# Interpolation fields of a deformable convolution: x hats once per band, spread by transfers, and y distances by one float32r broadcast per tap

**Profile.** How to read it: one execution, slowest core, us unless ns; L and a number is a source line. 1 busy time by engine, 2 the same in 40 slices (tenths; PEclk the granted TensorE clock), 3 DMA queues, 4 the chain that set the end, 5 groups by cost and what they waited for, 6 DMA issues and landing times.

```text
span 574.1 us, 7803 instructions; the slowest of 8 cores (571.2 to 574.1 us)
## 1 busy us (share of the span) xinstructions
PE 486.4 (85%) x2454; PEld 305.6 (53%) x2454; DVE 363.2 (63%) x815; ACT 346.9 (60%) x805; POOL 190.4 (33%) x404
## 2 busy tenths in 40 slices
PE   0499949999925798789999897999999999999990
PEld 0343314555514244457777674554676767877760
DVE  3402475798989688876766985454666666667504
ACT  1255501524431014998898985775998899999733
POOL 1000003666645068543652543031122343321000
PEclk9999968999966899899999998999999999999996
DMA  8766610514000000000000000000000002000003
GB/s 193 196 143 155 153 26 1 132 43 114 27 5 0 4 8 10 7 2 2 0 1 1 2 1 3 1 14 2 10 1 0 2 2 112 2 1 1 1 0 116
DMA packets 10405, 21.44 MB, mean 37 GB/s; under 512 B 3189, under 2 KB 5257, under 8 KB 10232
## 3 DMA queue, kind: packets, MB, share of 16 engines
q1 hardware_dynamic: 10360, 20.89, 14.1%
HBM read 5.27 MB, written 3.21 MB: 15 GB/s over the span
## 4 chain that ended last, share of the span: by engine, by line
PE 57%; ACT 15%; DVE 14%; issue 8%; SPq 3%; DMA 2%; POOL 1%; ACTq 0%; POOLq 0%; DVEq 0%
PE pair L1591 10%; PE pair L1602 8%; PE pair L1522 6%; PE pair L1575 6%; PE pair L1630 6%; ACT pair L993 5%; PE pair L1558 5%; PE pair L1559 4%; ACT S L997 3%; ACT sampled L971 3%; PE pair L1613 3%; PE pair L1494 2%; DVE S L1340 2%; DVE S L1330 2%; DMA x<-in_x 2%
## 5 line engine op out<-in xcount | busy, mean ns | idle before, releaser
L993 ACT ACTIVATE pair<-pair 121x560 f32<-121x560 f32 (+1 forms) x180 | 124.0, 689 | 35.2 <-PE pair L1630 34.9
L1330 DVE SCALAR_TENSOR_TENSOR S<-pair,S 121x280 f32<-121x280 f32 (+1 forms) x180 | 86.7, 482 | 74.2 <-ACT S L997 73.0
L1591 PE MATMUL pair<-S,gT 121*128 121x225 f32 (+3 forms) x416 | 132.0, 401 | 0.8 <-DVE S L1340 0.5
L1602 PE MATMUL pair<-sampled,def_w 128*128 128x280 f32 (+2 forms) x378 | 123.5, 415 | 0.7 <-ACT sampled L971 0.7
L1221 DVE SCALAR_TENSOR_TENSOR xp<-pair,gw,vp 128x448 f32<-128x448 f32 x119 | 78.3, 679 | 23.6 <-PE pair L1559 22.7
L971 ACT ACTIVATE sampled<-pair 128x225 f32<-128x225 f32 (+2 forms) x208 | 83.8, 404 | 15.4 <-PE pair L1591 14.3
L997 ACT ACTIVATE S<-pair 121x280 f32<-121x280 f32 (+1 forms) x180 | 78.7, 437 | 0.1
L1602 PEld LDWEIGHTS pair<-sampled,def_w 128*128 128x128 f32 x378 | 69.6, 190 | 13.8 <-issue 1.5
L1591 PEld LDWEIGHTS pair<-S,gT 121*128 121x128 f32 x416 | 67.6, 191 | 13.4 <-ACT sampled L971 3.4
L827 POOL TENSOR_TENSOR y_im<-y_im,xp 128x448 f32<-128x448 f32 x42 | 44.9, 1069 | 52.0 <-DVE xp L1227 47.4
L827 POOL TENSOR_TENSOR xp<-xp 128x448 f32<-128x448 f32 x42 | 45.4, 1081 | 39.6 <-DVE xp L1227 35.6
(11 more groups left out here) (155 smaller groups left out, 659.9 us busy)
## 6 DMA issues: line engine op xcount, KB each, us to landing
stage<-xp SPq DMA_DIRECT2D x48, 130.2 KB, 2.4
stage<-xp SPq DMA_DIRECT2D x72, 72.2 KB, 2.1
x<-in_x SPq DMA_DIRECT2D x2, 896.0 KB, 7.5
out<-d_im SPq DMA_DIRECT2D x1, 1568.0 KB, 5.2
x<-in_x SPq DMA_DIRECT2D x2, 672.0 KB, 9.2
out<-vp SPq DMA_DIRECT2D x3, 448.0 KB, 3.6
def_w<-in_def_w SPq DMA_DIRECT2D x1, 576.0 KB
sel<-in_sel SPq DMA_DIRECT2D x1, 429.6 KB
```

The lines of the kernel that those rows point to most:

```text
L993: nc.scalar.activation(both, both, ACT.Abs).then_inc(ax_ready.sem, 1)
L1330: nc.vector.scalar_tensor_tensor(to, bank[2 * (q % 2) + 1][0:SRC, 0:columns(q // TAPS)], -1.0, to, ALU.add, ALU.mult).then_inc(p_ready.sem, 1)
L1591: mm(bank[BANKS["sample", i, k][0][0]][:, 0:nt * SIZE[b] * SIZE[j]], gT[:, j, :], s_of(i)[:, t0:t0 + nt, :, START[j]:START[j] + SIZE[j]], ...
L1602: last = mm(bank[BANKS["conv", i, p][0][0]][:, 0:n], def_w[:, t, :], samples_of(i)[:, t, at:at + n], start=t == 0, stop=t == TAPS - 1)
```

**Old kernel.**

- time, median of 3 (lowest to highest): 576.99 us (576.66 to 577.14)
- profiled execution, its own time: 575.89 us
- its span, slowest core (all cores): 574.1 us (571.2 to 574.1)
- mean granted clock of the cores: 0.943 to 0.950
- PE busy: 486.4 us, 85%
- DVE busy: 363.2 us, 63%
- ACT busy: 346.9 us, 60%
- POOL busy: 190.4 us, 33%
- chain that ended last, by engine: PE 57%, ACT 15%, DVE 14%, issue 8%, SPq 3%, DMA 2%

**Computes.**

```
x = x + L0(gn(x))            # k conv, local attention weights, split attention
x = x + L1(gn(x))            # the deformable part, with its own group norm and ReLU

# L1, for each image of 128 channels x 56 x 56, weight 128 x 128 x 3 x 3, K = 9 taps
offset = conv3x3(x, offset_w) + offset_b            # 18 channels: (dy, dx) for each tap
py = base_y + off[:, :, 0]
px = base_x + off[:, :, 1]
y0, x0 = floor(py), floor(px); ty, tx = py - y0, px - x0
samp = corner(y0, x0, (1-ty)*(1-tx)) + corner(y0, x0+1, (1-ty)*tx) \
     + corner(y0+1, x0, ty*(1-tx)) + corner(y0+1, x0+1, ty*tx)   # zero outside the image
out = einsum('bkhwc,ock->bohw', samp, weight)       # sum over taps and channels
```

**Change tried.**

- x hats are no longer made per tap on 121 partitions. Once per band one bfloat16 matmul gives the x distances for 9 taps x 11 window columns (99 partitions), ScalarE turns them into hats, a transfer stores them to a buffer in DRAM (99 x 280 x 4 bytes for a middle band), and 11 transfers, one for each window row, spread them to the 121 source partitions (121 x 9 x 280 x 4 bytes). The field has four slots (`FIELDS`). The hats of band g+2 are made in step g; at the start of each image those of its first two bands are made at once.
- y distances of five taps at a time lie on 2 x 55 partitions (a rounded part and its remainder), from two bfloat16 matmuls per band, an absolute value, and a subtraction on VectorE. For each tap one float32r matmul against `hat_w` adds the parts, subtracts one and broadcasts to 121 sources. VectorE then does min(., 0) and the multiplication in one instruction; the separate cut is gone.
- The samples overwrite the field they came from; middle tiles of a middle band are evicted in pairs, so such a band has 6 pieces of samples instead of 10. Matmul columns of the samples stay the same.
- The bands of image 1 go in another order (1, 2, 0, 3, 4, 5, 9, 6, 7, 8).
- `sel` is no longer loaded (429.6 KB); `far_w` and `hat_w` are, and GpSimd rounds `hat_w` once.

```diff
@@ -46,12 +45,18 @@
 SRC = WIN * WIN
 START = [0] + [EDGE + TSTEP * i for i in range(TILES - 2)] + [HW - EDGE]
 SIZE = [EDGE] + [TSTEP] * (TILES - 2) + [EDGE]
-ORDER = list(range(TILES - 2)) + [TILES - 1, TILES - 2]
+ORDERS = ([*range(TILES - 2), TILES - 1, TILES - 2], [1, 2, 0, *range(3, 6), TILES - 1, *range(6, TILES - 1)])
+FIELDS = 4
 AXES = 2
 OFFCH = AXES * TAPS
 REP = 32
 CROWS = 5
 OFFK = 3 * REP + CROWS
+HAT_TAPS = 5
+HAT_GROUPS = -(-TAPS // HAT_TAPS)
+HAT_ONE = HAT_TAPS * WIN
+HAT_LOW = 64
+HAT_ROWS = HAT_LOW + HAT_ONE
 OFF_ROUNDS = ((0, 1, 2, 3), (4, 5, 6))
 QUARTER = 32
 QUARTERS = C // QUARTER
@@ -78,29 +83,40 @@
 def pieces(size):
+    if size * 2 * TSTEP * TAPS <= 512:
+        inner = [range(j, j + 2) for j in range(1, TILES - 1, 2)]
+    else:
+        inner = [range(j, j + 1) for j in range(1, TILES - 1)]
     out = []
-    for j in range(TILES):
-        n = size * SIZE[j]
-        if n * TAPS <= 512:
-            out.append((j, 0, TAPS))
+    for tiles in [range(0, 1), *inner, range(TILES - 1, TILES)]:
+        if size * TAPS * sum(SIZE[j] for j in tiles) <= 512:
+            out.append((tiles, 0, TAPS))
         else:
-            out += [(j, 0, 5), (j, 5, TAPS - 5)]
+            out += [(tiles, 0, 5), (tiles, 5, TAPS - 5)]
     return out
 def last_piece(band, tile):
-    return max(k for k, piece in enumerate(pieces(SIZE[band])) if piece[0] == tile)
-
-
-
-
+    return max(k for k, piece in enumerate(pieces(SIZE[band])) if tile in piece[0])
+
+
+def pieces_at(band, t, last):
+
+    n = len(pieces(SIZE[band]))
+    if n > TAPS:
+        return [t] if t < TAPS else list(range(TAPS, n))
+    at = tuple(range(n)) if last else SAMPLES_AT
+    return [at.index(t)] if t in at else []
+
+
+SAMPLES_AT = (0, 1, 3, 4, 6, 7)
 BANDS = IMAGES * TILES
 def band_of(g):
-    return ORDER[g % TILES]
+    return ORDERS[g // TILES][g % TILES]
...
@@ -162,8 +179,12 @@
     if g == BANDS or t == TAPS:
         return []
     q = g * TAPS + t
-    first = [q] if q % (TILES * TAPS) == 0 else []
-    return first + ([q + 1] if (q + 1) % (TILES * TAPS) else [])
+    first = [("dist", g, 1), ("dist", g + 1, 1), ("dist", g, 0), ("hats", q)] if q % (TILES * TAPS) == 0 else []
+    ahead = [("hats", q + 1)] if (q + 1) % (TILES * TAPS) else []
+    for a, lead in ((0, 1), (1, 2)):
+        if t == HATS_AT[a] and g % TILES + lead < TILES:
+            ahead += [("dist", g + lead, a)]
+    return first + ahead
 RING, CONV_WORK = ring_uses()
...
@@ -373,8 +391,8 @@
             take(("off", *at[:2]), 4 + at[1] if at[0] == 0 else 7)
         elif stage == "step":
             step, t = at
-            for q in hats_at(step, t):
-                take(("hats", q), 2 * (q % 2), 2 * (q % 2) + 1)
+            for use in hats_at(step, t):
+                take(use, *((use[1] % 2,) if use[0] == "hats" else (2, 3)))
             for use in RING[step][t]:
                 if use[0] == "sample":
                     ring(use)
...
@@ -483,9 +502,10 @@
             vp_0 = sb("vp_0", [C, PADW, PADW], scope=early)
             h_0 = sb("h_0", [C, PIX], F32R, scope=early)
             xp_0 = sb("xp_0", [C, PADW, PADW], scope=early)
-        S = sb("S", [C, s_edge + s_mid])
-        sampled = sb("sampled", [C, s_edge + s_mid])
+        fields = sb("fields", [C, s_edge + (FIELDS - 1) * s_mid])
         R_0 = sb("R_0", [OFFK, PIX], BF16)
+        far_of = [sb(f"far_{i}", [HAT_ROWS, HAT_GROUPS, rows * HW], F32R) for i, rows in enumerate((EDGE, TSTEP))]
+        hats_x = [sb(f"hats_x_{i}", [TAPS * WIN, rows * HW]) for i, rows in enumerate((EDGE, TSTEP))]
         gT = sb("gT", [SRC, TILES, C])
         win = sb("win", [C, 2, WIN_TILES * SRC])
...
@@ -652,12 +683,15 @@
             return PAIR_FIRST.index(p) if p in PAIR_FIRST else p - 3
+        def field_of(g):
+
+            slot, size = g % FIELDS, SIZE[band_of(g)]
+            assert size == TSTEP or slot == 0
+            at = s_edge + (slot - 1) * s_mid if slot else 0
+            return fields[:, at:at + TAPS * size * HW].rearrange("p (t r w) -> p t r w", t=TAPS, w=HW)
+
         def s_of(g):
-
-            b = band_of(g)
-            at = 0 if g % 2 == 0 else s_edge
-            assert SIZE[b] == TSTEP or at == 0
-            return S[0:SRC, at:at + TAPS * SIZE[b] * HW].rearrange("p (t r w) -> p t r w", t=TAPS, w=HW)
+            return field_of(g)[0:SRC]
         def s_tap(q):
             return s_of(q // TAPS)[:, q % TAPS].rearrange("p r w -> p (r w)")
...
+            return slice(START[tiles[0]], START[tiles[-1]] + SIZE[tiles[-1]])
         def part_of(i, p):
-            rows = SIZE[band_of(i)]
             tiles = PARTS[i][p]
-            return rows * START[tiles[0]], rows * sum(SIZE[j] for j in tiles), rows
+            return across(tiles), SIZE[band_of(i)] * sum(SIZE[j] for j in tiles)
+
+        def far_hats(g):
+            assert g % 2 == 0 or SIZE[band_of(g)] == TSTEP
+            return far_of[g % 2][:, :, 0:columns(g)]
+
+        def lines_x(g):
+
+            return dram["hats"][g % 2][0:WIN * TAPS * columns(g)]
         def columns(g):
             return SIZE[band_of(g)] * HW
...
@@ -762,6 +802,24 @@
                             sp.dma_start(R[a * REP:a * REP + OFFCH, c * CPX:(c + 1) * CPX], parts[j * REP:j * REP + OFFCH, a, i, :]
                                          ).then_inc(off_moved[c].sem, 16)
+            def store_hats(g):
+
+                sp.wait_ge(hats_x_made.sem, g + 1)
+                if g >= 2:
+                    spread = hats_x_in[(g - 2) % FIELDS]
+                    sp.wait_ge(spread.sem, spread.value((g - 2) // FIELDS + 1, 0))
+                sp.dma_start(lines_x(g).rearrange("(m n) -> m n", m=WIN * TAPS), hats_x[g % 2][:, 0:columns(g)]
+                             ).then_inc(hats_x_stored[g % 2].sem, 16)
+
+            def spread_hats(g):
+
+                sp.wait_ge(hats_x_stored[g % 2].sem, 16 * (g // 2 + 1))
+                if g >= FIELDS:
+                    sp.wait_ge(slot_mm.sem, SLOT["conv", g - FIELDS, 0] + 1)
+                to = s_of(g).rearrange("p t r w -> p (t r w)")
+                for r in range(WIN):
+                    sp.dma_start(to[r * WIN:(r + 1) * WIN], lines_x(g).rearrange("(c n) -> c n", c=WIN)).then_inc(hats_x_in[g % FIELDS].sem, 16)
+
             def store_out(n, d, index, ends):
                 at = 0
                 for end in ends:
@@ -774,6 +832,7 @@
             for tile, name in LOADS[:EARLY_LOADS]:
                 sp.dma_start(tile, dram[name]).then_inc(consts_in.sem, 16)
             load_x(1)
+            sp.dma_start(k_im[0:HAT_ROWS, 0:HAT_TAPS * SRC], dram["hat_w"]).then_inc(hat_w_in.sem, 16)
             stage_image(0)
             stage_image(1)
             for tile, name in LOADS[EARLY_LOADS:]:
@@ -781,6 +840,11 @@
             for n in range(IMAGES):
                 load_coords(n)
                 move_offsets(n, parts_of[n], R_of[n])
+                store_hats(n * TILES)
+                for g in range(n * TILES, (n + 1) * TILES):
+                    spread_hats(g)
+                    if g + 1 < (n + 1) * TILES:
+                        store_hats(g + 1)
             for n in range(IMAGES):
                 store_out(n, d_of[n], n, OUT_PARTS[n])
             stored = 16 * sum(len(ends) for ends in OUT_PARTS)
@@ -789,7 +853,7 @@
             sp.wait_ge(flag_set.sem, 1)
             with sp.If(sp.value_load(flag_i[0:1, 0:1], min_val=0, max_val=C) > 0):
-                sp.dma_start(sel[:, :, 0:SLOW_SRC], dram["slow_sel"]).then_inc(slow_in.sem, 16)
+                sp.dma_start(slow_sel, dram["slow_sel"]).then_inc(slow_in.sem, 16)
                 for m in range(IMAGES):
                     move_offsets(IMAGES + m, parts_of[0], R_of[0])
                     store_out(IMAGES + m, d_im, m, (FINISH,))
...
@@ -804,6 +868,9 @@
                     pool.memset(im[:, edge, :], 0.0).then_inc(pool_set.sem, 1)
                     pool.memset(im[:, 1:HW + 1, edge:edge + 1], 0.0).then_inc(pool_set.sem, 1)
             pool.wait_ge(pool_set.sem, N_POOL)
+            pool.wait_ge(hat_w_in.sem, 16)
+            pool.tensor_copy(hat_w[:].rearrange("p t s -> p (t s)"), k_im[0:HAT_ROWS, 0:HAT_TAPS * SRC]
+                             ).then_inc(hat_w_set.sem, 1)
             def root(n, i, kind):
...
-                at = SIZE[b] * START[j]
-                nc.scalar.activation(samples_of(i)[:, t0:t0 + nt, at:at + n], src, ACT.Copy,
-                                     scale=1.0 if i < ACT_CUTS else -1.0).then_inc(slot_read.sem, 1)
+                src = bank[BANKS["sample", i, k][0][0]][:, 0:nt * n]
+                to = field_of(i)[:, t0:t0 + nt, :, across(tiles)]
+                if len(tiles) == 1:
+                    to = to.rearrange("p t r w -> p (t r) w")
+                    src = src.rearrange("p (q w) -> p q w", w=SIZE[tiles[0]])
+                else:
+                    to = to.rearrange("p t r (j w) -> p j (t r) w", j=len(tiles))
```

(216 more changed lines are left out.)

33 lines of the change are left out of this document (17 added, 16 removed).

**Effect.** The kernel now needs 14.5% more time.

The changed kernel takes 660.94 us (657.85 to 662.29) against 576.83 us before (576.53 to 577.14): ratio 1.1451, 95% interval 1.1409 to 1.1492, so 84 us slower. The profiled execution's span is 658.6 us on the slowest core, 649.5 to 658.6 over all; the cores' mean granted clock was between 0.943 and 0.950 before and is between 0.883 and 0.897 now.

What follows compares the result with a forecast made beforehand. TensorE was taken to set the pace, with short waits on the hat chain. Gain 31 us (16 from broadcasts, 15 from stalls) minus 23 us at the starts: 8 us less, 569 us, range 556 to 584.

Steps and rivals of the forecast that it cites:

- the two first spreads: At each image's start, moving 1.95 MB for image 0 and 1.2 MB for image 1: 12 and 8 us estimated.
- Transfers of later bands have three slots of slack and stay off the path: In bands after each image's start, x-hat transfers were claimed to have three slots of slack, so no cost was counted.
- The round trip at each start: Each image's first product waits for x hats to reach DRAM and return; matmul, hats and store 3 us each image.
- 23 us for both: Cost of both image starts: 26 us, some 6 given back, about 3 for a clock that falls in idle time.
- the sum: Whole kernel: gain 31 us minus cost 23 us, so 8 us less.
- The price of the float32r broadcast: Per-tap broadcast on TensorE: about 0.13 us for 280 columns replaces a pair of 0.25; 16 us in all bands.
- the disappearance of the stalls: At stalled taps, lighter ScalarE and VectorE work should mostly end TensorE's waits for a field bank: 15 us over 20 bands.
- the 31 us forecast: Gain over the bands: 16 us from float32r broadcasts and 15 us from stalls going.
- The forecast's warning case: Eleven transfers of ten-kilobyte rows run at 119 GB/s: starts cost 16 and 11 us plus fixed parts, half the stalls recovered.

**Why the prediction was wrong: 569 us forecast, 661 us measured.**

**The main cause of the outcome is the transfer that spreads the x hats.** It moves 1.22 MB for a middle band and 1.95 MB for an edge band, eleven rows at a time into eleven neighbouring partitions. With a ninth of the bytes (the x hats of one tap in nine) and all other work the same, the kernel took 609.7 us instead of 660.9. The prediction priced the two first spreads at 12 and 8 us, which is 150 to 160 GB/s, from a load that writes all 128 partitions and itself came to 119 GB/s. This term failed: measured were 23.7 us for the first and 13.6 us for image 1's, at 91 and 102 GB/s while their packets ran:

```profile
453.80 4.42 SPq L821 DMA_DIRECT2D fields<-hats  x11
...
467.41 0.45 DVE L1401 SCALAR_TENSOR_TENSOR fields<-pair,fields 121x280 f32<-121x280 f32 x1 [16.22 <-DMA fields<-hats]
```

What the runs leave as the limit is the set of receiving partitions. Rows a ninth as long (90 GB/s, 673.3 us for the kernel) and rows from another place in DRAM (661.5 us) changed nothing to the better. Eleven transfers of eleven rows over partitions that lie 11 apart reached 142 GB/s and 629.9 us, one transfer of 121 rows 148 GB/s and 628.2 us (these last three kernels in one execution each). In the first of these two, and probably in the second, the rows under way at the same time also read one line of the buffer, and no run separates that; but the input loads, which read a different place for each row and write all 128 partitions, moved a row at 26 GB/s against 8.4 GB/s here. The Trainium skill (SBUF — State Buffer, "Door 1: The DMA port swizzle") puts four neighbouring partitions on one of 16 ports of 27.2 GB/s each; eleven neighbours then reach three or four, 82 to 109 GB/s as an estimate from that page. The edge bands' 91 to 93 GB/s lie in it; the middle bands' 98 to 117 GB/s lie at its upper end and above. By the same rule partitions 11 apart reach seven or eight ports, 190 to 218 GB/s as an estimate from that page; the run had 142, so there something else came first, and what it is stays open.

**"Transfers of later bands have three slots of slack and stay off the path" was wrong: they had the time of one band.** Of the four field slots one holds the band being multiplied, one the band being sampled and one the band being convolved. A spread can leave only when the convolution of the band four before it has ended, and that is just before the first product of the band ahead of it. SyncE's queue stood at that condition 14 times, 55.0 us in all. Image 1's first edge band shows what follows:

```profile
SPq L818 <- PE pair L1671: 55.0, 14, 6.4
```

```profile
483.57 4.17 SPq L821 DMA_DIRECT2D fields<-hats  x11
...
484.25 0.79 DVE L1401 SCALAR_TENSOR_TENSOR fields<-pair,fields 121x280 f32<-121x280 f32 x2
...
506.57 1.16 DVE L1401 SCALAR_TENSOR_TENSOR fields<-pair,fields 121x448 f32<-121x448 f32 x2 [8.52 <-DMA fields<-hats]
```

The x hats are stored at 479.34, the slot comes free and the spread leaves at 483.57, the band ahead begins at 484.25, and VectorE then waits 8.52 us for the spread. A middle band's rows need 10 to 12 us and fit into a band's 14 us; an edge band's need 21 us and do not. In image 1 the two stretches in front of an edge band's first product took 22.3 and 23.8 us where with the first tap alone they took 13.7 and 13.9. That is most of the 20.4 us that image 1 lost behind its first band. That more lead would hide these spreads is argued from the trace; no run gave them more.

**The round trip at each start was mis-sized in its fixed part as well.** It was put at 3 us for matmul, hats and store, and took 11.5 us at image 0, from 230.81 to the issue of the spread at 242.31: the store, ready at 232.3 us, left at 240.05, behind nine moves at 0.74 us each in the same queue. Issued ahead of them it saved 11.6 us over the two images (592.65 against 604.29 us). The stall leaves TensorE at half its clock: 0.50 while it idles, 0.66 in the 14 us after. In all, the kernel reached image 0's first product 39.9 us later than before and lost another 19.5 us into image 1, where the forecast had 23 us for both.

**One cost was not in the sum at all.** GpSimd waits for the load of the broadcast matrix in front of the first group norm's root, 20.75 us instead of 14.80. Moved behind it: 5.4 us less (604.29 against 609.72).

**The price of the float32r broadcast was right, the disappearance of the stalls was not.** From a convolution tap past the broadcast to the samples took 0.61 us instead of 0.73. But the prediction laid the stalls on ScalarE's two passes per tap and counted 15 us for their going. ScalarE did lose 134 us of work, and the bands ran as long as before, because a new in-order wait took its place (152.1 and 152.5 us against 153.7 and 154.0, with the first tap alone): once per band VectorE stands at a subtraction until ScalarE has taken two absolute values in a row, with finished broadcasts waiting for their product behind it. With the subtraction one tap later, and only the first tap spread and both starts repaired, the kernel took 571.8 us instead of 592.7. Then the bands away from the starts are 22 us shorter than in the kernel before, against the 31 us forecast; the new order of image 1's bands is in this number.

**The sum of what the runs took off**, one after the other, from 660.9 to 571.8 us: bytes of the spread 51.2, rounding 5.4, queue order 11.6, subtraction 20.9. These are steps of one sequence; in another order they could share differently, as no run repaired the later ones with all bytes moving. The forecast's warning case, 582 us with the spreads at the 119 GB/s of one input load, had the right mechanism and too high a rate (its second spread, 1.2 MB, comes to 10 us at that rate and not to 11); it priced the starts only, and left out both the bands behind them and the orders in the queues.

**What to carry to other kernels.**

Price a transfer from one that writes the same partitions: its rate goes with how many and which partitions one transfer covers at a time, far more than with row length or source. Count a new producer's lead from the event that frees its buffer to the one that needs its result: four slots of which three are in use give it one turn of the loop, and what takes longer than a turn is waited for. And when a new instruction enters an in-order engine, look at what it waits for and who stands behind it: moving a 0.8 us subtraction by one tap was worth 21 us, and moving a 0.7 us rounding 5.

**What the runs showed of the hardware.**

- Eleven rows of 16,128 bytes into neighbouring partitions took 1.93 us each, into partitions 11 apart 1.15 us, with 11 under way at a time in both. Cut into nine pieces each, the rows moved at the same 90 GB/s. In the input loads, which write all 128 partitions, a row of 7,168 bytes took 0.27 us.
- The DMA share was 0.69 for transfers of 11 long rows, 0.67 for the one of 121 rows and 0.745 for 11 times nine short rows; 11 engines of 16 are 0.69. The Trainium skill (DMA: Bandwidth & Descriptors, the section on why a DMA increments its semaphore by 16, "How many engines") has the number of engines as the largest one up to 16 that divides the slowest dimension of both sides, which is 11 here; the shares of the long rows agree. By that rule shorter rows, with the 11 still outermost, do not reach all 16 engines, and their 0.745 is not far above 11 of 16.
- After 26 us of idle TensorE the granted clock of the next 14 us was 0.66, and after VectorE's 16 us wait at image 1 that of the next 14 us was 0.80; full speed is 1.00.
